# Gathers of heads 1 to 7 tied, two by two, to the weighted sums

**Profiler page.** How to read it: one execution, slowest core, us unless ns; L and a number is a source line. 1 busy time by engine, 2 the same in 40 slices (tenths; PEclk the granted TensorE clock), 3 DMA queues, 4 the chain that set the end, 5 groups by cost and what they waited for, 6 DMA issues and landing times. The chain is left out here.

```text
span 2907.2 us, 31873 instructions
## 1 busy us (share of the span) xinstructions
PE 1606.5 (55%) x7386; PEld 1234.3 (42%) x7386; DVE 2381.6 (82%) x8326; ACT 762.2 (26%) x1884; POOL 1961.6 (67%) x2064
## 2 busy tenths in 40 slices
PE   6847735565456445563555445554555445654555
PEld 6846624453334334442344334442344333432444
DVE  6678889999788888888888878888888878888873
ACT  5737611222122211221122112221122112221122
POOL 0001767777777777777777777777777777777774
PEclk8958856786578656785677656775678567765677
DMA  4200223333333333333333333333333333333332
GB/s 159 96 1 10 79 86 106 108 105 106 105 108 106 107 105 105 108 105 106 105 108 105 106 105 108 105 106 106 105 108 105 106 105 108 105 107 105 105 105 76
DMA packets 109528, 291.26 MB, mean 100 GB/s; under 512 B 34128, under 2 KB 41808, under 8 KB 107344
## 3 DMA queue, kind: packets, MB, share of 16 engines
q0 software_dynamic: 98304, 268.57, 32.6%
q1 hardware_dynamic: 10080, 20.97, 2.1%
q10 hardware_dynamic: 1008, 0.33, 0.0%
HBM read 288.69 MB, written 1.05 MB: 100 GB/s over the span
## 5 line engine op out<-in xcount | busy, mean ns | idle before, releaser
L282 POOL DMA_INDIRECT ring<-table,rows x2048 | 1954.1, 954 | 749.7 <-issue 587.3
L736 DVE SCALAR_TENSOR_TENSOR ps<-ring,wgt,ps 128x256 f32<-128x256 f32 x1792 | 865.5, 483 | 316.6 <-DMA ring<-table,rows 290.3
L1529 PE MATMUL ps<-ident,work 128*128 128x128 f32 x1088 | 261.3, 400 | 531.2 <-PEq L1522 531.2
L1529 PEld LDWEIGHTS ps<-ident,work 128*128 128x128 f32 x1088 | 202.0, 211 | 586.1 <-issue 586.1
L1543 PE MATMUL ps<-pts,work 128*128 128x128 f32 x2176 | 422.2, 360 | 35.4 <-PEq L1541 34.6
L1543 PEld LDWEIGHTS ps<-pts,work 128*128 128x128 f32 x2176 | 384.7, 267 | 84.1 <-issue 81.6
L1514 PE MATMUL ps<-work,qT 128*128 128x512 f32 (+3 forms) x576 | 312.3, 683 | 65.3 <-PEq L1511 65.3
L1249 ACT ACTIVATE pts<-ps 128x512 f32<-128x512 f32 (+2 forms) x320 | 168.8, 533 | 337.9 <-ACTq L1248 337.6
L1241 ACT ACTIVATE work<-ps,nmax 128x128 f32<-128x128 f32 (+15 forms) x128 | 149.4, 1167 | 327.5 <-ACTq L1239 327.5
L1506 PE MATMUL ps<-ident,work 128*128 128x128 f32 x128 | 46.8, 366 | 322.8 <-PEq L1504 322.7
L1514 PEld LDWEIGHTS ps<-work,qT 128*128 128x128 f32 x576 | 125.5, 239 | 196.9 <-issue 196.9
(11 more groups left out here) (234 smaller groups left out, 2688.5 us busy)
## 6 DMA issues: line engine op xcount, KB each, us to landing
ring<-table,rows POOLq DMA_INDIRECT x2048, 2.8
staged<-adj_in SPq DMA_DIRECT2D x16, 1024.0 KB, 4.9
xs<-x_in SPq DMA_DIRECT2D x4, 256.0 KB, 6.4
wpkq<-w_pkq SPq DMA_DIRECT2D x8, 128.0 KB, 2.6
out<-xs SPq DMA_DIRECT2D x1, 832.0 KB, 4.4
keyd<-pk_keys SPq DMA_DIRECT2D x16, 32.0 KB, 2.8
wo<-w_o SPq DMA_DIRECT2D x8, 64.0 KB
out<-xs SPq DMA_DIRECT2D x1, 192.0 KB, 2.1
```

The source lines that it names most:

```text
L282: nc.gpsimd.indirect_dma_start(ring[:, t % RING, k, :], None, table_d, bass.IndirectOffsetOnAxis(ap=rows[:, t % RING, k:k + 1], axis=0),). ...
L736: return v.scalar_tensor_tensor(out, row, w, acc_ps, ALU.mult, ALU.add)
L1529: ins = m.transpose(ps[:, 2 + (parity + b) % 2, j % 4 * P:(j % 4 + 1) * P], prob[:, t % 2, j * P:(j + 1) * P], ident[:, :])
```

**Timings so far.**

| | before |
|---|---|
| median of 3 runs | 2908.06 us (2904.01 to 2908.72) |
| profiled execution: its time, its span | 2909.09 us, 2907.2 us |
| POOL busy, of the span | 1961.6 us, 67% |
| POOL gathers (L282) | 2048, 1954.1 us busy, 954 ns each, 749.7 us idle before them |
| DVE busy, of the span | 2381.6 us, 82% |
| DVE weighted sums (L736) | 1792, 865.5 us, 483 ns each, 316.6 us idle before them, 290.3 us of it for the gathers |
| PE, ACT busy | 55%, 26% |
| the gathers' transfers | 268.57 MB, 32.6% of 16 DMA engines |

**Task.**

```python
def _L1_ffn_ref(x, Wq_pk, pk_keys, Wq, keys_table, values_table, Wo):
    ...
    q = (x @ Wq).reshape(b, n, HEADS, DIM) * DIM ** (-0.5)
    kv_scores, indices = _pk(x, Wq_pk, pk_keys)          # 16 best of 128*128 rows, softmax of their scores
    offsets = jnp.arange(HEADS, dtype=indices.dtype) * NUM_KV
    ind = indices + offsets[None, None, :, None]
    k = jnp.einsum('bnhk,bnhkd->bnhd', kv_scores, keys_table[ind])
    v = jnp.einsum('bnhk,bnhkd->bnhd', kv_scores, values_table[ind])
    sim = jnp.einsum('bihd,bjhd->bhij', q, k)
    ...                                                  # causal softmax
    out = jnp.einsum('bhij,bjhd->bhid', attn, v)
    return out.transpose(0, 2, 1, 3).reshape(b, n, HEADS * DIM) @ Wo
```

**Patch.** In heads 1 to 7 POOL waits on a new semaphore, `paced`, before each second gather and takes 1 from it. VectorE adds 1 after every second weighted sum of these heads, and after the last six pairs of sums of head 0; so pair n of the gathers waits for pair n-6 of the sums. Head 0 of POOL is written out, without the waits, and heads 1 to 7 are the loop.

```diff
+PAIR = 2
+LEAD = 6
...
-        slot_free = sem("slot_free")
+        slot_free, paced = sem("slot_free"), sem("paced")
...
-            def gather(t):
+            def gather(t, paired):
...
                 for k in range(TOPK):
+                    if paired and k % PAIR == 0:
+
+                        pool.wait_ge(paced, 1)
+                        pool.sem_inc(paced, -1)
                     nc.gpsimd.indirect_dma_start(
...
-            with pool.Fori(0, HEADS):
+            for t in range(T):
+                gather(t, False)
+            with pool.Fori(1, HEADS):
                 for t in range(T):
-                    gather(t)
+                    gather(t, True)
...
-            def sum_odd(t, k):
+            def sum_odd(t, k, first):
 
                 settle()
                 sum_rows(t, k).then_inc(dve_done, c.one())
                 settle()
+                if not first or t == T - 1 and k // PAIR >= TOPK // PAIR - LEAD:
+                    dve.sem_inc(paced, 1)
...
                 dve.sem_inc(slot_free, 1)
+                if not first or t == T - 1:
+                    dve.sem_inc(paced, 1)
```

More of the change, by code:

```diff
@@ L810, in step @@
                     v.tensor_copy(kv[:, 0, :], acc[:, 0, :]).then_inc(kv_full, 1)
-                sum_odd(t, 1)
+                sum_odd(t, 1, first)
                 sum_even(t, 2)
@@ L818, in step @@
                     score_max((t - 1) % T)
-                sum_odd(t, 3)
+                sum_odd(t, 3, first)
                 landed(h, t, 1)
@@ L825, in step @@
                     score_max((t - 1) % T)
-                sum_odd(t, 5)
+                sum_odd(t, 5, first)
                 sum_even(t, 6)
@@ L831, in step @@
                     weigh_1((t + AHEAD - 1) % T)
-                sum_odd(t, 7)
+                sum_odd(t, 7, first)
                 landed(h, t, 2)
@@ L838, in step @@
                     weigh_2((t + AHEAD - 1) % T)
-                sum_odd(t, 9)
+                sum_odd(t, 9, first)
                 sum_even(t, 10)
@@ L842, in step @@
                     find_best(a)
-                sum_odd(t, 11)
+                sum_odd(t, 11, first)
                 landed(h, t, 3)
@@ L847, in step @@
                     find_best_replace(a)
-                sum_odd(t, 13)
+                sum_odd(t, 13, first)
                 sum_even(t, 14)
```

**Effect.**

| | before | after |
|---|---|---|
| median of 5 runs each | 2904.29 us (2904.01 to 2908.72) | 2922.64 us (2917.22 to 2923.58) |
| profiled execution: its time, its span | 2909.09 us, 2907.2 us | 2917.22 us, 2915.3 us |
| gathers on POOL: busy, mean, idle before them | 1954.1 us, 954 ns, 749.7 us | 1953.9 us, 954 ns, 762.4 us |
| VectorE's waits for gathers, at its sums | 290.3 us | 227.6 us |

The kernel is slower by over 0.2%, as forecast. With five runs the median of the kernel before is 2904.29 us; the forecast was added up from the 2908.06 us of its first three.

What follows compares the result with a forecast made beforehand. The prediction took POOL's stream of gathers to bound the eight heads: 2908.1 us, plus 8.9 us at the start of head 1, plus 3 us at five loop turns, gives 2920 us, between 2913 and 2930.

Steps and rivals of the forecast that it cites:

- POOL bounds, and what it stands moves the end by as much: POOL's gathers from head 1 on: 1791 intervals of 1.250 us without a hole; any stand moves the end equally.
- The waits cost nothing where their signals are early: POOL's queue passes the added instructions some 12 gathers (15 us) ahead, so the gap stays at 0.30 us.
- The first pair of head 1 is held 8.9 us: It waits for sum 5 of head 0's last tile, so its gather starts near 644.15 instead of 635.25 us.
- Five turns of the loop cost 0.6 us each, 3 us together: At a head's first step VectorE stands 3.8 us; head 2's pair starts 0.6 us late; five turns, about 3 us.
- Elsewhere the signals come over 3 us early: After head 1's first pair VectorE waits for the gathers, so most signals come over 3 us early.
- The way to the other side, a shorter gap between gathers,: Shorter-held queue cuts 10 ns per gather, 18 us over 1792, ending at 2902 us; faster by over 0.2%: 4%.
- More would be lost if POOL's own turn of the loop came into sight: The turn, hidden behind 12 queued gathers, would show 3.8 us six times, giving 2943 us at most.

**Why the prediction was right, and where its terms were off.**

The main cause: POOL's stream of gathers bounds the eight heads at 1.250 us a gather without a gap, and in the changed kernel POOL stood 13.2 us between gathers, 8.8 us of it at the start of head 1, where VectorE's sums are furthest behind. For 12.6 of the 13.2 us POOL waited for a late sum. The prediction said 2920 us by that mechanism, 12 us more than its base of 2908.1 us; measured were 2922.64 us, by the ratio 15 us more than before, and 11 us more in a second comparison. That 2920 and 2922.64 lie so close is in part luck: the base was 4 us over the five-run median of the kernel before (2904.29 us).

- *POOL bounds, and what it stands moves the end by as much.* Right. With one wait alone, which held POOL 9.0 us at the start of head 1, the kernel took 8.7 us more.
- *The waits cost nothing where their signals are early.* Right. With all waits and signals in place, but sixteen pairs of lead, the ratio to the kernel before was 0.9998 (0.9989 to 1.0008).
- *The first pair of head 1 is held 8.9 us, since VectorE is furthest behind there.* Right: 8.8 us in one trace and 8.3 us in another. In the kernel before, at 635.25 us, where that gather stood, POOL was 16 gathers ahead of the sums (VectorE began the last tile of head 0 at 636.05), and a lead of 12 gathers cuts that reserve at one blow. The reserve looked idle, but POOL never stands in the kernel before, so there was no idle time in which it could have been rebuilt.
- *Five turns of the loop cost 0.6 us each, 3 us together, since VectorE stands at the first step of each head.* The place was right and the size too small: the traces have 4.4 and 4.9 us. Two steps of the working were off. The sums that count are sum 1 and sum 5 (from 0) of a head's first tile, which let a gather go that POOL has next. First, 0.6 us is by how much sum 5 was late in head 2, where VectorE stood 3.81 us. Its stands grow shorter from head to head (3.81, 3.69, 3.53, 3.35, 3.15 us), and by the times of before, with 0.86 us from signal to gather, sum 5 is late by 0.6, 0.5, 0.4, 0.2 and 0 us: 1.7 us and not 3. Second, the term took VectorE's signals as free. In the changed kernel POOL stood 0.9, 0.9, 0.8, 0.8 and 0.4 us at these places for late sums, 3.8 us together. Of these 2.1 us more, 1.1 us (0.23 us a turn) are the two signals between sum 1 and sum 5 (5.41 us apart and not 5.18 us); the rest came ahead of sum 1, and signals and scatter of the stands were not taken apart there. That the traces show two holds a turn, for sum 1 and for sum 5, does not add to it: what sum 1 takes, sum 5 need not take again. The last 0.65 us are a gap before a gather that waits for no signal, of open cause. That the 3 us came as near as they did is luck: the two errors worked against each other. With the waits taken from head 1 alone the short holds gave 5.3 us in the trace and 5.6 us in the time.
- *Elsewhere the signals come over 3 us early.* Right for most tiles: in the trace of the changed kernel some 85% of those past a head's first one had sum 1 over 3 us before it was needed, the tightest by 1.1 us.
- *The way to the other side, a shorter gap between gathers,* did not come: the gap stayed at 0.30 us.
- *More would be lost if POOL's own turn of the loop came into sight.* It did not here: with six pairs of lead the first gather of each of heads 2 to 7 starts on time. With five pairs it did, at 1.1 to 1.5 us a head, and that kernel took 2939.17 us.

What was 15 us in one comparison and 11 in the other is 13.2 us in the traces. Two things that differ between executions are large enough for such a difference: the end after the last gather took 33.1 us in the kernel before at a granted clock of TensorE of 0.77, and 30.2 us in the changed one at 0.85; and the pace of the gathers moved the whole stream by 5 us. Which of them made it isn't shown.

**What to carry to other kernels.**

A limit on how far a producer may run ahead costs nothing per wait as long as the producer's queue reaches it with the signal given; beyond that it costs about what it makes the bounding engine stand (9.0 us held, 8.7 us lost), and none of it came back here. Look for the moments when the consumer is furthest behind (the entry after a prefetch, the turn of a loop, the widest step) and set the lead by those, plus the time from signal to start, here 0.85 us. Below the lead at which the ordinary step still fits, the cost jumps from a few us at special places to some us in every step: here from 32 us with five pairs to 248 us with four.

**What the runs showed of the hardware.**

- POOL's queue runs far ahead of its gathers. In the kernel before, the instructions that precede a tile's first gather were passed when 12 gathers of the tile before were still to start. The Trainium skill, page "Advanced Engine Details and Errata", section "Engine Queue Depths", states a depth of 8 for GpSimd; the trace has more in flight than that, and the trace decides here. With this run-ahead kept, 812 gathers had a new wait passed ahead of them without starting later, and the turn of the loop did not show; with a lead of five pairs the turn showed.
- The turn of a loop is a matter of microseconds. VectorE stood 3.15 to 3.81 us at it in the kernel before, and POOL needed 4.0 to 4.2 us, worked out from the kernel with a lead of five pairs, where it had no run-ahead to hide it. The Trainium skill, page "Advanced Engine Details and Errata", section "Control Flow Timing", gives 51 ns for a branch and 108 ns for one with a comparison; the turns here are far longer. The Trainium skill, page "Runtime: NRT & Kernel Launch", section "Instruction fetch mechanics", says that a taken branch to a page of instructions not at hand must first fetch it; that the stands here are such fetches no run has shown.
- With a signal between two sums of VectorE, of which the second reads what the first wrote, the two take 1.11 us, and 0.99 us without: 0.12 us a signal.
- A gap of 0.64 us before a gather that waits for no signal was seen only in kernels in which POOL stands for late sums: once in each trace of the changed kernel (0.65 and 0.64 us), and at every seventh tile with a lead of four pairs. Its cause stays open.
- The pace of the gathers itself differs a little between executions: 1.2500 us each in four traces (before, after, the single hold, the lead of 16), 1.2526 and 1.2528 us in two (the repeat of the changed kernel, head 1 freed), already in head 0, ahead of any new wait. Over the stream that is 5 us. Its cause stays open; kernels with the new waits have either pace.
